# Graph layer on one core: the sync queue fetches one edge tile of every odd block, row by row

**Profiler page.** One profiled execution on the slowest core, in us unless ns is written; L12 is line 12 of the kernel. 1 busy time (PEld: TensorE's weight loads), 2 busy tenths in 40 slices (PEclk: granted clock), 3 DMA queues, 4 the chain that ended last, 5 costly groups with the idle time before them and its releaser, 6 DMA issues.

```text
span 3484.2 us, 37166 instructions
## 1 busy us (share of the span) xinstructions
PE 2129.6 (61%) x10858; PEld 1613.2 (46%) x10858; DVE 1442.6 (41%) x3363; ACT 893.7 (26%) x2104; POOL 1643.8 (47%) x1705
## 2 busy tenths in 40 slices
PE   7984545545555456454455554545555457999998
PEld 6762333433333334333343343333333336999997
DVE  7862333332333333323333232322333235777777
ACT  4540111111111111111111111111111114555555
POOL 2236566655665565655666565655665650000000
PEclk9996767777777677776777767767677778999999
DMA  5333333333333333333333333333333331222221
GB/s 148 108 107 96 94 100 98 100 97 98 98 102 94 95 97 97 102 95 90 98 101 102 92 98 95 99 97 93 96 97 96 100 90 63 73 72 72 72 70 58
DMA packets 192237, 327.00 MB, mean 94 GB/s; under 512 B 32703, under 2 KB 138216, under 8 KB 192200
## 3 DMA queue, kind: packets, MB, share of 16 engines
q0 software_dynamic: 80160, 219.14, 22.0%
q1 hardware_dynamic: 111624, 107.01, 9.7%
q10 hardware_dynamic: 416, 0.39, 0.0%
HBM read 275.21 MB, written 51.20 MB: 94 GB/s over the span
## 4 chain that ended last, share of the span: by engine, by line
another core or an unknown queue 37%; PE 29%; issue 16%; DVE 8%; ACT 6%; DMA 2%; ACTq 1%; SPq 0%; DVEq 0%
PE pd L1136 8%; PE pa L1121 4%; PE pc L1121 4%; PE pd L998 4%; DMA work<-in_x 2%; PE pa L1092 2%; PE pa L1091 2%; PE pd L984 2%; PE pd L991 1%; PE pd L1044 1%; ACT work L762 1%; DVE bst L1184 1%; ACT yT L651 1%; DVE ring L1357 1%
## 5 line engine op out<-in xcount | busy, mean ns | idle before, releaser
L638 POOL DMA_INDIRECT ring<-xn_table,idxb x1661 | 1582.6, 953 | 1042.1 <-issue 648.9
L1092 PE MATMUL pa<-ring,ohh 128*128 128x257 f16 x1661 | 483.8, 312 | 141.2 <-issue 140.8
L1091 PE MATMUL pa<-ring,ohh 128*128 128x256 f16 x1661 | 482.4, 311 | 129.9 <-issue 129.7
L1354 DVE TENSOR_TENSOR ring<-ring 64x514 f32<-64x514 f32 x49 | 33.7, 689 | 818.0 <-ACT ring L737 745.1
L991 PE MATMUL pd<-work,KS_s 128*128 128x256 f32 x196 | 94.0, 575 | 381.9 <-DVE work L1389 381.9
L1136 PE MATMUL pd<-parts 128*128 128x256 f32 (+1 forms) x1568 | 312.2, 282 | 1.8 <-DVE parts L1523 1.8
L1092 PEld LDWEIGHTS pa<-ring,ohh 128*128 128x128 f16 x1661 | 183.0, 110 | 264.8 <-issue 197.0
L1345 DVE TENSOR_TENSOR ohh<-pc,edges 128x512 f16<-128x512 f32 (+1 forms) x391 | 270.6, 718 | 77.3 <-remote 47.7
L1044 PE MATMUL pd<-ident,ring 128*128 128x128 f32 x196 | 53.7, 428 | 388.7 <-ACT ring L744 353.7
L984 PE MATMUL pd<-work,mats 128*128 128x256 f32 x392 | 137.5, 485 | 231.9 <-ACT work L750 160.9
L1091 PEld LDWEIGHTS pa<-ring,ohh 128*128 128x128 f16 x1661 | 184.2, 111 | 193.4 <-issue 149.1
(11 more groups left out here) (197 smaller groups left out, 3814.8 us busy)
## 6 DMA issues: line engine op xcount, KB each, us to landing
ring<-xn_table,idxb POOLq DMA_INDIRECT x1661
yT<-in_x SPq DMA_DIRECT2D x24, 512.0 KB, 4.0
xn_table<-ring SPq DMA_DIRECT2D x24, 512.0 KB, 4.8
work<-in_x SPq DMA_DIRECT2D x48, 256.0 KB
x_rows<-work SPq DMA_DIRECT2D x48, 256.0 KB
y_rows<-work SPq DMA_DIRECT2D x48, 256.0 KB
work<-y_rows SPq DMA_DIRECT2D x24, 512.0 KB, 4.4
work<-x_rows SPq DMA_DIRECT2D x24, 512.0 KB, 3.8
```

The source lines that it names most:

```text
L638: pool.indirect_dma_start(out=msgs[:, k, 0:PARTS * D], out_offset=None, in_=xn_table[:, :], in_offset=bass.IndirectOffsetOnAxis(ap=idxb[:, ...
L1091: mm(pa[:, t % 2, 0:D], oh[:, slot, :], msgs[:, k, 0:D], start=begins, stop=False, skip_group_check=True)
L1092: ins = mm(pa[:, t % 2, 0:D + 1], oh[:, slot, :], msgs[:, k, D:2 * D + 1], start=False, stop=ends, skip_group_check=True)
```

**Starting point.**

| what | value |
|---|---|
| median of three runs | 3482.87 us (3482.11 to 3506.88) |
| the profiled execution, its own time | 3485.72 us |
| span of its profile | 3484.2 us |
| granted TensorE clock, mean over the span | 0.789 |
| PE busy | 2129.6 us (61%) |
| PE weight load busy | 1613.2 us (46%) |
| VectorE busy | 1442.6 us (41%) |
| ScalarE busy | 893.7 us (26%) |
| GpSimd busy | 1643.8 us (47%) |
| first and last gather start | 243.1 us, 2861.7 us |

**Task.**

```python
xn = _layernorm(x)                       # x: 12500 x 256
edge_index = jnp.stack([src, dst])       # 212500 edges, sorted by dst

# the part around the change: mean of the neighbours' rows
msgs   = x[src]                          # here x is xn
summed = segment_sum(msgs, dst, N)
counts = segment_sum(ones, dst, N)
agg    = summed / maximum(counts, 1)
gnn    = relu(agg @ W_l.T + b_l + xn @ W_r.T) + xn

x = x + gnn + linear_attention(xn)       # elu+1 features, 8 heads
x = x + moe_ffn(_layernorm(x))           # 2 of 8 experts, gated, layer norm at the end
```

**Change tried.** In odd blocks tile 27 (in batch 6, tiles 25 to 29) is no longer gathered by GpSimd. The sync queue loads the tile's 128 node numbers into one row of SBUF, reads them eight at a time into registers, and issues one transfer of 1 KB for each row, with its address in the register, into a 35th slot. It does so in three pieces: rows 0 to 39 in the even block before, between the store of y and the load of x; rows 40 to 87 there too, behind the load of x; rows 88 to 127 in the odd block itself, behind its store of y and ahead of its load of x. At tile 27 TensorE waits for all 128 rows. There are 24 such odd blocks. The counts that others wait for are adjusted, and one wait uses `iota_placed` in place of `ones_set`.

```diff
+    OWN, OWN_BATCH = 27, 6
...
-        MSGS = TB * SLOT // 2
+        MSGS = (TB + 1) * SLOT // 2
...
+        def is_own(k, u):
+
+            return k == OWN and u == 1
+
+        def own_index(b):
+
+            return src[bass.ds((b * TB + OWN) * P, P)].rearrange("(a n) -> a n", a=1)
...
+            for u in range(2):
+                sp.wait_ge(s[f"xn_stored{u}"], quad_dmas(NQ - u, u))
+            sp.dma_start(own_row, own_index(1)).then_inc(s["own_index"], 16)
+
+            def read_rows(b, p0, p1):
+
+                for p in range(p0, p1, OWN_REGS):
+                    nodes = nc.values_load_multi_w_load_instructions(
+                        own_row[0:1, p:p + OWN_REGS], engines=[mybir.EngineType.SP], min_val=0, max_val=N - 1,
+                        skip_runtime_bounds_check_because="src holds node numbers")[1]
+                    for i, node in enumerate(nodes):
+                        sp.dma_start(msgs[p + i:p + i + 1, TB, 0:PARTS * D], xn_table[bass.ds(node, 1), :])\
+                            .then_inc(s[f"own_rows{(p + i) // (P // 2)}"], 16)
+
+            OWN_REGS = 8
+            OWN_CUTS = (0, 40, 88, P)
+
+            def own_tile(b, u, part):
+
+                if isinstance(b, int) and b + 1 - u > NB - 2:
+                    return
+                if u == 0 and part == 0:
+                    sp.wait_ge(s["own_index"], 8 * (b + 2))
+                    wait(sp, s["batch_used"], NBT * (b - 1) + OWN_BATCH + 1)
+                    sp.sem_inc(s["waits_taken"], 1)
+                step = 2 * u + part
+                if step < 3:
+                    read_rows(b + 1 - u, OWN_CUTS[step], OWN_CUTS[step + 1])
+                if step == 2 and not (isinstance(b, int) and b + 2 > NB - 2):
+                    sp.dma_start(own_row, own_index(b + 2)).then_inc(s["own_index"], 16)
...
                     block_io(sp, y_rows, yr, d, s["y_stored"], True)
+                own_tile(b, u, 0)
                 if not (isinstance(b, int) and b >= NB - 1):
                     sp.wait_ge(s["based"], b + 1)
                     block_io(sp, x, xr, b + 1, s["xr_loaded"], False)
+                own_tile(b, u, 1)
...
                     for k in batch_tiles(b, q):
+                        if is_own(k, u):
+                            continue
                         pool.indirect_dma_start(
...
-                            pe.wait_ge(s["ones_set"], 1)
-                        mm(pa[:, t % 2, 0:D], oh[:, slot, :], msgs[:, k, 0:D], start=begins, stop=False, skip_group_check=True)
-                        ins = mm(pa[:, t % 2, 0:D + 1], oh[:, slot, :], msgs[:, k, D:2 * D + 1], start=False, stop=ends,
+                            pe.wait_ge(s["iota_placed"], 1)
+                        if is_own(k, u):
+                            for h in range(2):
+                                pe.wait_ge(s[f"own_rows{h}"], 4 * P * (b + 1))
+                        at_k = TB if is_own(k, u) else k
+                        mm(pa[:, t % 2, 0:D], oh[:, slot, :], msgs[:, at_k, 0:D], start=begins, stop=False, skip_group_check=True)
+                        ins = mm(pa[:, t % 2, 0:D + 1], oh[:, slot, :], msgs[:, at_k, D:2 * D + 1], start=False, stop=ends,
                                  skip_group_check=True)
```

More of the change, by code:

```diff
@@ L69, in build_layer @@
     AHEAD = NBT
+    OWN, OWN_BATCH = 27, 6
+    assert BATCH[OWN_BATCH][0] <= OWN < BATCH[OWN_BATCH][1] and LAST > OWN
     PARTS = 2
@@ L142, in build_layer @@
         SLOT = PARTS * D + 2
-        MSGS = TB * SLOT // 2
+        MSGS = (TB + 1) * SLOT // 2
         msgs = ring[:, 0:MSGS].bitcast(F16).rearrange("p (k r) -> p k r", r=SLOT)
         strips = ring[:, MSGS:MSGS + KEPT * SW].rearrange("p (n d) -> p n d", d=SW)
-        assert MSGS + KEPT * SW <= RING
+        own_row = ring[0:1, MSGS + KEPT * SW:MSGS + KEPT * SW + P].bitcast(I32)
+        assert MSGS + KEPT * SW + P <= RING
         oh = ohh[:, :].rearrange("p (k w) -> p k w", w=WIN)
@@ L244, in build_layer @@
             idx_ready gathered0 gathered1 gathered2 gathered3 gathered4 gathered5
-            gathered6 gathered7 oh_ready batch_used strip_taken halves_added strips_scaled agg_made agg_taken ones_set
+            gathered6 gathered7 oh_ready batch_used strip_taken halves_added strips_scaled agg_made agg_taken
             xr_loaded xn2_ready xt2_turned xt2_ready q_made eq_made phq_made nrm_made nrm_eps nrm_rec qhat_made
-            cnt_max cnt_rec based o_made rl_made x1_made d_bn d_mv d_rstd d_stats
+            own_index own_rows0 own_rows1 cnt_max cnt_rec based o_made rl_made x1_made d_bn d_mv d_rstd d_stats
             y_made yt_turned yt_ready x1_stored y_stored
@@ L319, in batch_tiles, with batch_gathers @@
             return range(k0, min(k1, LAST) if isinstance(b, int) and b == NB - 1 else k1)
-        def batch_gathers(b, q):
+        def batch_gathers(b, q, u):
             k0, k1 = BATCH[q]
+            own = 8 if q == OWN_BATCH else 0
             if isinstance(b, int) and b == NB - 1:
-                return 16 * ((k1 - k0) * b + len(batch_tiles(b, q)))
-            return 16 * (k1 - k0) * (b + 1)
+                return 16 * ((k1 - k0) * b + len(batch_tiles(b, q))) - own * b
+            return (16 * (k1 - k0) - own) * b + (16 * (k1 - k0) - own * u)
+        def is_own(k, u):
+            return k == OWN and u == 1
+        def own_index(b):
+            return src[bass.ds((b * TB + OWN) * P, P)].rearrange("(a n) -> a n", a=1)
         def is_int(v, n):
@@ L387, in build_layer @@
             reached += COVER[-1][2]
+        assert OWN not in [k for k, _, _ in COVER]
         SPLITS = 2 * PARTS - 1
@@ L697, in indices @@
                 if not (isinstance(b, int) and b < 2):
-                    act.wait_ge(s[f"gathered{q}"], batch_gathers(b - 2, q))
+                    act.wait_ge(s[f"gathered{q}"], batch_gathers(b - 2, q, u))
                 nc.scalar.activation(idxb[:, u * TB + ks[0]:u * TB + ks[-1] + 1], idx[:, bass.ds(b * TB + ks[0], len(ks))], ACT.Copy)\
@@ L1081, in stage3 @@
                             pe.wait_ge(s["oh_ready"], NBT * b + q + 1)
-                            pe.wait_ge(s[f"gathered{q}"], batch_gathers(b, q))
+                            pe.wait_ge(s[f"gathered{q}"], batch_gathers(b, q, u))
                         slot = k % SLOTS
@@ L1332, in _ @@
             dve.wait_ge(s["xn_stored1"], quad_dmas(NQ - 1, 1))
-            V.memset(msgs[:, :, PARTS * D:SLOT], 1.0).then_inc(s["ones_set"], 1)
+            V.memset(msgs[:, :, PARTS * D:SLOT], 1.0)
             V.tensor_copy(pc[:, 0, 0:WIN + STRIP], iota_f[:, :]).then_inc(s["iota_placed"], 1)
```

**Forecast.** The prediction took a loop through several engines, not one engine, to set the time. It summed 15 us per odd block and 3 us per even block, less 1.25 us, to about 17 us a pair, 400 us: 3860 us (3600 to 4250).

**Outcome.** The kernel now needs 37.4% more time.

The changed kernel takes 4794.58 us (median of ten runs, 4780.19 to 4815.94) against 3490.9 us for the kernel before (ten runs): 1.374 times as long, with an interval of 1.370 to 1.378. That is 1304 us more, or 54 us for each of the 24 pairs of blocks.

A forecast was written before the change was run, and what follows sets the result against it.

The forecast's parts named there:

- the gathers saved: One GpSimd gather fewer in 24 odd blocks: 30 us at most, and less, because GpSimd already waits in each block.
- TensorE waits at tile 27 for the last 40 rows: Odd block, after its store of y: forty rows take some 22 us to issue, so TensorE waits about 20 us.
- the middle piece: Rows 40 to 87, in the even block behind the load of x: the prediction's sum had no term for them.
- the row: One row transfer on the sync queue: estimated at 0.55 us, from single transfers 0.50 us apart.
- the first piece: Even block, between store of y and load of x: 40 rows (22 us) fill a 17 to 25 us gap, costing 3 us.
- The allowance for recovery: Odd block: 15 us counted although TensorE waits about 20 us, since gathers run ahead meanwhile and later waits shrink.

**Why the prediction was wrong, and what the main cause is.**

The direction was right: slower was forecast at 3860 us (3600 to 4250), and 4794.58 us came out: some 370 us of loss were forecast (its own sum, 17 us for each of 24 pairs, gives 400) and 1304 came.

**The main cause.** The sync queue works in order, and the rows occupy it for 41.5 + 48.6 + 27.3 = 117 us of a pair of blocks that lasted 107.8 us before and 163.9 us after. The stores of x1 and y and the load of x stand behind them, and TensorE and ScalarE wait for rows and loads that are issued late. Most of that occupation is the price of an address in a register: with constant addresses, and so without register loads, arithmetic and moves, the same 128 transfers a pair lost 119 us in place of 1304; with one transfer for eight rows and all loads kept the loss was 81 us.

**Right: the gathers saved are worth little.** At most 30 us was forecast. GpSimd's gathers fell by 27.9 us, and this is nowhere to be seen in the time.

**Right in mechanism, too small in size: TensorE waits at tile 27 for the last 40 rows.** A wait of 20 us was forecast, reckoned from a store of y at its old place. It was 47 us (1133.9 us over 24 blocks): the piece took 27.3 us where 22 had been reckoned, and the other 20 us are the lateness of that store itself.

**The step that failed most: the middle piece was reckoned as nothing.** The sum went through the first and the last 40 rows, and the 48 rows behind the load of x had no term. Between that load and the store of x1 lay 16.7 us before, and 32.7 us between it and the store of y (medians, start to start); the 48 rows took 48.6 us, and the two stores came 52.1 and 52.6 us behind the load. So the store of x1 was some 35 us late, and the store of y with the last piece behind it some 20 us. No run left this piece out, so its share of the 1304 us by itself is not measured. Fetching the rows without using them showed that the wait at tile 27 is not itself the cause: it vanished, ScalarE's wait for the load of x rose from 864.3 to 2018.6 us, and the kernel still took 4691.2 us, 1228 us more than the kernel before on that chip.

**The term that was mis-sized: the row.** It was taken as 0.55 us, from transfers with fixed addresses 0.50 us apart. Undisturbed it is 0.66 us, of which 0.24 us is a share of a 1.92 us load of eight registers that the estimate did not price. Loading registers only once for each piece took the loss from 1304 to 583 us. Beside gathers it is up to 2.3 us: with 8 gathers a block in place of 34, the first piece fell from 41.5 to 27.2 us. Both together turned the first piece, reckoned as 22 us in a gap of 17 to 25, into 41.5 us, and the load of x behind it came 42 us after the store of y in place of 21: 21 us late, where 3 had been counted.

**The allowance for recovery shows nowhere.** Of the 20 us of waiting, 5 were expected to be made good as gathers ran ahead. The waits for rows and the growth of the wait for x sum to 1133.9 + 187.8 = 1322 us, against 1304 us lost: by this account, which no run tested by itself, nothing was made good. Moving the last piece a block earlier did not help either (4724.15 us, 1260 us more than the kernel before on that chip), for the queue stays just as occupied.

**What to carry to other kernels.**

Work given to a queue that looks idle is priced by the whole occupation per round, piece by piece, against the gap that each later entry of that queue leaves; a piece without a consumer near it still delays all that stands behind it. Price a transfer with its address in a register by all its instructions and its share of the register load (here 0.66 us a row undisturbed), and not by the spacing of transfers with fixed addresses. Where TensorE waits at a tile, ask what the producer's queue did before: taking the wait away only moved it.

**What the runs showed of the hardware that was not expected.**

There are stretches with GpSimd's gathers in flight in which the sync queue passes one instruction every 0.70 us, address arithmetic and moves included. With 8 gathers a block in place of 34 these stretches vanish: 40 rows then take 27.2 us in place of 41.5. The longer loop of the sync queue is not their cause: with few gathers it is as long as in the changed kernel, and with constant addresses, where it is short, a slow stretch still had 22 rows of one instruction each in 14.16 us. TensorE has the same pace in the kernel before, at the head of a block beside gathers (its timeline, start us, us):

```profile
1621.04 0.37 PE L1091 MATMUL pa<-ring,ohh 128*128 128x256 f16 x1 [1.74 <-issue]
...
1622.45 0.38 PE L1092 MATMUL pa<-ring,ohh 128*128 128x257 f16 x1 [1.04 <-issue]
...
1623.85 0.37 PE L1091 MATMUL pa<-ring,ohh 128*128 128x256 f16 x1 [1.02 <-issue]
```

A weight load and a matmul, two instructions, take 1.4 us there. What the gathers take away from the queues was not tried and stays open; not every stretch with gathers is slow.

The longer loop also seems to be fetched anew in each round. The page of the changed kernel on its instruction queue, which had 18 packets before:

```profile
q14 instruction: 133, 1.09, 0.1%
```

With the short loops (eight rows a transfer, constant addresses) it is 20 and 21 packets. At the loop's jump the chain of the changed kernel shows

```profile
1848.50 2.53 issue
```

It is 2.5 us here. The loop has 22 rounds and so 21 jumps back; in these 21 pairs 2.8 to 3.3 us lie between the last row of the middle piece and the store of x1, in the other three at most 0.7 us. So 21 times 2.5, some 50 us in all, is an estimate of what the jumps cost. The Trainium skill (Runtime: NRT & Kernel Launch, section Instruction fetch mechanics) says that a taken branch whose target lies outside the current window forces a fetch before execution can go on; the packets and the gap agree with that.
